# Attention in a fused adaLN, attention and mixture-of-experts kernel: groups unrolled, row maxima turned by TensorE through the exponential ring, two groups in one output bank, maxima six pairs ahead

**Trace summary.** The page is one execution under the profiler, slowest core; times in us unless marked ns, Lnnn a source line. Parts: engine busy times, 40 slices in busy tenths (PEclk is TensorE's granted clock), DMA queues, the critical chain, the costliest instruction groups (busy, mean ns, idle before and its releaser), DMA issues.

```text
span 359.4 us, 5694 instructions
## 1 busy us (share of the span) xinstructions
PE 313.1 (87%) x1759; PEld 164.8 (46%) x1759; DVE 234.3 (65%) x408; ACT 169.5 (47%) x312; POOL 97.5 (27%) x100
## 2 busy tenths in 40 slices
PE   7799969978894988988898898889998879999991
PEld 4342334323331333333333333334554569999991
DVE  6746886876892767977887797877375732223231
ACT  1014215755672756777677677767561111111110
POOL 6442595639970000000000000000010662232222
PEclk9599995998996989999999999999999899999998
DMA  7618526565339051454245235303030417501100
GB/s 226 224 34 262 130 44 235 147 198 161 92 108 239 10 162 43 121 161 133 40 153 160 64 101 161 118 14 107 3 117 0 166 52 227 177 30 46 35 25 25
DMA packets 27131, 40.88 MB, mean 114 GB/s; under 512 B 5669, under 2 KB 18757, under 8 KB 26986
## 3 DMA queue, kind: packets, MB, share of 16 engines
q1 hardware_dynamic: 24826, 33.70, 30.9%
q0 software_dynamic: 2288, 6.96, 6.4%
HBM read 30.28 MB, written 10.53 MB: 114 GB/s over the span
## 4 chain that ended last, share of the span: by engine, by line
PE 40%; DVE 21%; SPq 19%; DMA 9%; issue 7%; ACT 1%; POOL 1%; DVEq 0%; POOLq 0%; ACTq 0%
SPq L356 18%; DVE sb_negmax L764 13%; DMA sb_qx<-sb_shift_rows 8%; PE max_pair L1377 8%; PE bank L1392 8%; PE bank L1127 5%; PE bank L1135 4%; PE max_pair L1115 2%; PE bank L1039 2%; DMA mod_scratch<-sb_experts 1%; PE max_pair L1010 1%; DVE sb_negparts L772 1%; PE max_pair L1155 1%; PE bank L1338 1%; PE max_pair L1182 1%
## 5 line engine op out<-in xcount | busy, mean ns | idle before, releaser
L764 DVE TENSOR_REDUCE sb_negmax<-max_pair 128x2 f32<-128x1024 f32 x128 | 150.7, 1219 | 43.4 <-PE max_pair L1115 42.7
L630 ACT ACTIVATE sb_probs<-bank 128x512 f32<-128x512 f32 x256 | 137.3, 602 | 68.8 <-PE bank L1127 67.5
L1127 PE MATMUL bank<-sb_qx,sb_kx 64*128 64x512 f32 x256 | 98.5, 478 | 24.3 <-DMA sb_qx<-sb_shift_rows 24.2
L1127 PEld LDWEIGHTS bank<-sb_qx,sb_kx 64*128 64x128 f32 x256 | 41.9, 195 | 97.3 <-ACT sb_probs L630 72.1
L1115 PE MATMUL max_pair<-sb_kx,sb_qx 62*128 62x512 f32 x256 | 66.2, 463 | 4.6 <-DVE sb_attn L793 2.3
L1135 PE MATMUL bank<-sb_probs,sb_vs 128*9 128x512 f32 x512 | 70.1, 621 | 0.0
L522 POOL TENSOR_TENSOR sb_rstd<-sb_rstd,sb_minus_half 128x4 f32<-128x4 f32 x2 | 2.1, 1028 | 172.0 <-DVE sb_rstd L706 172.0
L1115 PEld LDWEIGHTS max_pair<-sb_kx,sb_qx 62*128 62x128 f32 x256 | 30.1, 198 | 23.7 <-DVE sb_negmax L764 12.2
L1377 PE MATMUL max_pair<-sb_attn,sb_experts 128*128 128x128 f32 x256 | 29.8, 276 | 0.6 <-DVE sb_attn L964 0.6
L1377 PEld LDWEIGHTS max_pair<-sb_attn,sb_experts 128*128 128x128 f32 x256 | 29.5, 192 | 1.0 <-issue 0.7
L1392 PE MATMUL bank<-sb_experts,sb_late 128*128 128x256 f32 x128 | 29.0, 380 | 0.0
(11 more groups left out here) (166 smaller groups left out, 286.6 us busy)
## 6 DMA issues: line engine op xcount, KB each, us to landing
sb_experts<-w_in SPq DMA_DIRECT2D x16, 1024.0 KB, 5.8
sb_qx<-qx_scratch SPq DMA_DIRECT2D x32, 128.0 KB, 4.8
sb_kx<-kx_scratch SPq DMA_DIRECT2D x32, 64.0 KB, 4.7
sb_qx<-sb_shift_rows SPq DMA_DIRECT2D x128, 2.0 KB
qx_scratch<-sb_experts POOLq DMA_DIRECT2D x3, 512.0 KB, 4.4
routed_scratch<-sb_experts POOLq DMA_DIRECT2D x1, 1040.0 KB, 7.2
sb_probs<-routed_scratch SPq DMA_DIRECT2D x8, 130.0 KB, 2.3
sb_x<-x_in SPq DMA_DIRECT2D x2, 512.0 KB, 4.4
```

What stands on the lines that cost most here:

```text
L630: nc.scalar.activation(probs[:, j % 2, i, :], exp_bank[EXP_RING[G * j + i]][:], ACT.Exp, scale=SCALE).then_inc(exp_done, 1)
L764: nc.vector.tensor_reduce(negmax[:, buf, :, i, j], max_pair[turn][:], AX_X, ALU.max, negate=True).then_inc(slot_taken, 1)
L1127: nc.tensor.matmul(exp_bank[EXP_RING[n]][:], kx[rows_h, slot, j * P:(j + 1) * P].bitcast(F32R), qx[rows_h, slot, i // HALVES, :].bitcast(F ...
```

**Timings so far.**

| | before |
|---|---|
| median of 3 runs | 361.13 us (360.64 to 362.47) |
| the profiled execution | 361.12 us, span 359.4 us |
| PE / DVE / ACT / POOL busy | 313.1 / 234.3 / 169.5 / 97.5 us |
| mean granted TensorE clock | 0.944 |
| PE waiting for the shift rows' DMA (L1127) | 24.2 us |

**Computes.**

```python
# x (2, 512, 256), D = 256, 32 query heads, 8 key and value heads, head size 8
mod = (silu(c) @ wmod).reshape(2, 6, 1, 256)      # sa, ca, ga, sb, cb, gb
h = layernorm(x) * (1 + ca) + sa
Q, K, V = h @ Wq.T + bq, h @ Wk.T + bk, h @ Wv.T + bv
Q, K = rope(Q), rope(K)                           # K, V serve 4 query heads each
w = softmax(Q @ K.T / sqrt(8))                    # per head 512 x 512
x = x + ga * ((w @ V) @ Wo.T + bo)
h = layernorm(x) * (1 + cb) + sb
x = x + gb * moe(h)                               # top-1 gate, 8 experts, capacity 128, 256 -> 1024 -> 256, GELU
```

**Modification.** The groups are written out on every engine in place of the loops. The split maxima are turned by one TensorE transpose into a bank of the exponential ring (as a tile of its own, ahead of the last exponential tile of a group's second step), ScalarE copies them to SBUF, and two DMAs in place of eight bring them to the query operand. Two groups share one output bank: the values are laid out with zeros, so that a product writes 18 rows with one group's 9 in use, and the copy, the turn and the division come once in two groups. The copy of each group's values on VectorE is gone. The maxima of a group end with the first step of the group before it, so that its shift is made three steps before it is needed.

```diff
-    SHIFT_DMAS = HALVES * P // 32
+    WIDE = 2 * (HD + 1)
...
         xres = sb("x", [P, NT, D], F32)
-        vx = sb("vx", [P, NG, TB * (HD + 1)], F32)
-        vs = sb("vs", [P, SLOTS, TB, HD + 1], F32)
+        vx = sb("vx", [P, NG * TB * WIDE + HD + 1], F32)
...
         expert_no = sb("expert_no", [P, NT, E], F32)
         g_work = sb("g_work", [P, 2, NT, E], F32)
         g_one = sb("g_one", [P, 8, NT], F32)
         onehot = sb("onehot", [P, NT, E], BF16)
         gate_e, is_top = g_work[:, 0], g_work[:, 1]
...
@@ -268,35 +268,41 @@
         block = ctx.enter_context(nc.Block())
 
 
-        AHEAD = PAIRS * TB + PAIRS * TB // 2
-        TURNED = 2 * PAIRS
-
-        def first_slot(g):
-
-            return AHEAD if isinstance(g, int) and g == 0 else (PAIRS * TB + 1) * g + AHEAD - 1
-
-        def max_slot(g, j, i):
-
-            if isinstance(g, int) and g == 0:
-                return PAIRS * j + i
-            if isinstance(g, int) and g == 1 and j < TB // 2:
-                return PAIRS * (TB + j) + i
-            from_g = g - 2 if j < TB // 2 else g - 1
-            step = (j + 2) % TB
-            late = 0 if step < 2 or (isinstance(from_g, int) and from_g == 0) else 1
-            return first_slot(from_g) + PAIRS * step + i + late
-
-        def turned_slot(g):
-
-            if isinstance(g, int) and g >= NG - 2:
-                return max_slot(NG - 1, TB - 1, PAIRS - 1) + g + 4 - NG
-            return first_slot(g + 1) + TURNED
-
-
-
-
-        TURNS = (NG - 4) // SLOTS
-
+        AHEAD = TB - 1
+        TURN_AT = (1, 2)
+
+
+        slot_no_of, tile_no_of = {}, {}
+
+        def next_slot(key):
+            slot_no_of[key] = len(slot_no_of)
+
+        def next_tile(key):
+            tile_no_of[key] = len(tile_no_of)
+
+        def maxima_of(g, j):
+            n = g * TB + j + TB + AHEAD
+            return n // TB, n % TB
+
+        for n in range(TB + AHEAD):
+            for i in range(PAIRS):
+                next_slot(("max", n // TB, n % TB, i))
+        for g in range(NG):
+            for j in range(TB):
+                if maxima_of(g, j)[0] < NG:
+                    for i in range(PAIRS):
+                        next_slot(("max", *maxima_of(g, j), i))
+                for i in range(G):
+                    next_tile(("exp", g, j, i))
+                    if (j, i) == TURN_AT and g + 1 < NG:
+                        next_tile(("shift", g + 1))
+                if j == 1 and g > 0 and g % 2 == 0:
+                    next_slot(("out", g // 2 - 1))
+        next_slot(("out", NG // 2 - 1))
+
+        def exps_taken_to(g, j):
+
+            return tile_no_of["exp", g, j, G - 1] + 1
 
 
         @block.sync
...
-            def load_shift(buf, u):
-
+            def load_shift(g):
+
+                n = PARTS * PAIRS * TB
                 for h in range(HALVES):
-                    rows_h = qx[BASE[h] + SHIFT_ROW:BASE[h] + BROWS, u, :, :].rearrange(
-                        "a i (q r t) -> a r (i q) t", q=TB, r=P // 32)
-                    for r in range(P // 32):
-                        from_row = 32 * r + h * PARTS * PAIRS * TB
-                        sp.dma_start(rows_h[:, r], shift_rows[from_row:from_row + PARTS * PAIRS * TB, buf, :]
-                                     ).then_inc(shift_in[u], 16)
+                    sp.dma_start(qx[BASE[h] + SHIFT_ROW:BASE[h] + BROWS, g % SLOTS, :, :].rearrange(
+                        "a i (q t) -> a (i q) t", q=TB), shift_rows[h * n:(h + 1) * n, g % 2, :]
+                        ).then_inc(shift_in[g % SLOTS], 16)
...
+            load_shift(0)
+
+            def period(g):
+                if g + 3 < NG:
+                    if g > 0:
+                        sp.wait_ge(tile_filled, tile_no_of["exp", g - 1, TB - 1, G - 1] + 1)
+                    if g + 3 == 6:
+                        sp.wait_ge(rows_in_dram, 1)
+                    if g + 3 == HKV:
+                        sp.wait_ge(rows_in_dram, 2)
+                    if g + 3 == HKV + 6:
+                        sp.wait_ge(rows_in_dram, 3)
+                    load_group(g + 3, (g + 3) % SLOTS)
+                if g + 1 < NG:
+                    sp.wait_ge(tile_taken, tile_no_of["shift", g + 1] + 1)
+                    load_shift(g + 1)
+                if g == HKV:
+                    sp.wait_ge(rows_in_dram, 4)
+                if g < 2 * (E - 1):
+                    chunk = wbuf[:, g * CHUNK:(g + 1) * CHUNK]
+                    if g % 2:
+                        sp.dma_start(chunk.rearrange("p (t d) -> p t d", t=FT), w2_v[g // 2]).then_inc(w_in[1], 16)
+                    else:
+                        sp.dma_start(chunk.rearrange("p (c f) -> p c f", c=DC), w1_v[g // 2]).then_inc(w_in[0], 16)
...
             copy_rotated(4)
             copy_rotated(5)
 
...
+            def save_shift(g):
+
+                act.wait_ge(tile_filled, tile_no_of["shift", g] + 1)
+                if g >= 2:
+                    act.wait_ge(shift_in[(g - 2) % SLOTS], 16 * HALVES * ((g - 2) // SLOTS + 1))
+                nc.scalar.copy(shift_rows[:, g % 2, :],
+                               exp_bank[tile_no_of["shift", g] % 3][0:PARTS * G * TB, 0:P]).then_inc(tile_taken, 1)
+
+            def save_o(pair):
+
+                act.wait_ge(pv_done, 2 * TB * (pair + 1))
+                nc.scalar.copy(osb[:], o_bank[:]).then_inc(o_saved, 1)
+
+            for g in range(NG):
                 for j in range(TB):
                     for i in range(G):
-                        act.wait_ge(b_done, 16 * g + 4 * j + i + 1)
-                        if i == 0 and not (v == 3 and isinstance(it, int) and j < 2):
-                            act.wait_ge(pv_done, 4 * g + j - 1)
-                        nc.scalar.activation(probs[:, j % 2, i, :], exp_bank[EXP_RING[G * j + i]][:], ACT.Exp,
-                                             scale=SCALE).then_inc(exp_done, 1)
-                        if (j, i) == (0, 2) and not (v == 3 and isinstance(it, int)):
-                            save_o(4 * g)
-
-            def save_o(steps):
-
-                act.wait_ge(pv_done, steps)
-                nc.scalar.copy(osb[:], o_bank[:]).then_inc(o_saved, 1)
-
-            period(-1, 3)
-            with act.Fori(0, TURNS) as it:
-                for v in range(SLOTS):
-                    period(it, v)
-            for v in range(3):
-                period(TURNS, v)
-            save_o(4 * NG)
+                        n = tile_no_of["exp", g, j, i]
+                        act.wait_ge(tile_filled, n + 1)
+                        if i == 0 and TB * g + j >= 2:
+                            act.wait_ge(pv_done, TB * g + j - 1)
+                        nc.scalar.activation(probs[:, j % 2, i, :], exp_bank[n % 3][:], ACT.Exp,
+                                             scale=SCALE).then_inc(tile_taken, 1)
+                        if (j, i) == TURN_AT and g + 1 < NG:
+                            save_shift(g + 1)
+                        if (j, i) == (0, G - 1) and g > 0 and g % 2 == 0:
+                            save_o(g // 2 - 1)
+            save_o(NG // 2 - 1)
...
-            def take_max(slot, turn, buf, j, i):
-                dve.wait_ge(slot_filled, slot + 1)
-                nc.vector.tensor_reduce(negmax[:, buf, :, i, j], max_pair[turn][:], AX_X, ALU.max,
+            def take_max(g, j, i):
+                n = slot_no_of["max", g, j, i]
+                dve.wait_ge(slot_filled, n + 1)
+                nc.vector.tensor_reduce(negmax[:, g % 2, :, i, j], max_pair[n % 2][:], AX_X, ALU.max,
                                         negate=True).then_inc(slot_taken, 1)
 
-            def split_max(g, buf):
-
-                dve.wait_ge(slot_taken, max_slot(g, TB - 1, PAIRS - 1) + 1)
-                whole = negmax[:, buf].rearrange("p h i j -> p h (i j)")
+            def split_max(g):
+
+                dve.wait_ge(slot_taken, slot_no_of["max", g, TB - 1, PAIRS - 1] + 1)
+                if g == 1:
+                    dve.wait_ge(first_turned, 1)
+                elif g > 1:
+                    dve.wait_ge(tile_filled, tile_no_of["shift", g - 1] + 1)
+                whole = negmax[:, g % 2].rearrange("p h i j -> p h (i j)")
                 hi, lo = (negparts[:, :, a].rearrange("p h i j -> p h (i j)") for a in range(PARTS))
                 nc.vector.tensor_copy(hi.bitcast(F32R), whole).then_inc(neg_hi, 1)
                 dve.wait_ge(neg_hi, g + 1)
                 nc.vector.tensor_tensor(lo, whole, hi, ALU.subtract).then_inc(neg_done, 1)
 
-            def turn_shift(g, buf, slot, turn):
-
-                dve.wait_ge(neg_done, g + 1)
-                if slot is not None:
-                    dve.wait_ge(shift_in[slot], 16 * SHIFT_DMAS * turn)
-                nc.vector.transpose(shift_rows[:, buf, :],
-                                    negparts[:].rearrange("p h a i j -> p (h a i j)")).then_inc(shift_saved, 1)
-
-            def copy_v(g, u):
```

(295 more changed lines are left out.)

43 lines of the change are left out of this document (21 added, 22 removed).

**Effect.** Run time went down by 9.1%.

| | before | after |
|---|---|---|
| median | 361.8 us (360.64 to 364.82) | 329.33 us (328.26 to 330.19) |
| ratio after to before | | 0.909, 95% interval 0.902 to 0.916 |
| span of the profiled execution | 359.4 us | 326.5 us |
| PE / DVE / ACT / POOL busy | 313.1 / 234.3 / 169.5 / 97.5 us | 303.2 / 229.2 / 165.5 / 98.1 us |
| mean granted TensorE clock | 0.944 | 0.974 |

What follows compares the result with a forecast made beforehand. VectorE was to bound a group at 10.2 us, plus 0.8 us making 11.0; 14 periods then take 154 us instead of 187.9, gaining 34 us, less 4 us given back: 361 - 30 = 331 us, range 320 to 344.

Steps and rivals of the forecast that it cites:

- The shift leaves the circle: Steady groups: maxima ending three steps before their group starts take SyncE's issues and the landing off the 12.47 us circle.
- VectorE as the new bound: Steady groups: VectorE, relieved of some 0.5 us of work a group, bounds the period at about 10.2 us.
- 0.8 us for coupling: Steady groups: 0.8 us added because TensorE, in order between VectorE and ScalarE, won't keep VectorE full; 11.0 us a group.
- 14 periods: First group to fifteenth: 187.9 us before, 154 us at 11.0 us a group, a gain of 34 us.
- 4 us given back for early groups: Early groups: 4 us taken off the gain, without a row of its own, for whatever else slowed them.
- Nothing changes behind attention: Everything behind attention: no change in time, so the kernel takes 361 - 30 = 331 us.
- The strongest rival: Ring's extra tile and maxima's double buffer lock three engines, over 13.5 us a group, say 365 us; slower given 0.03.

**Why the prediction was right in its time, and wrong in what bounds the new period.**

**The main cause.** The kernel got 33 us faster because each group no longer waits for its shift rows. Before, a group's first exponential tiles waited for eight DMAs that SyncE issued one after the other at 0.65 us each, behind maxima that could only be finished once the group ahead had started: a closed circle of 12.47 us a group, up to 16.8 us in early groups, where one landing took 5.8 us in place of 1.66. TensorE's matmuls waited 24.2 us for these DMAs before and not at all after, and over the 14 periods from the first group's start to the fifteenth's its idle time fell from 24.8 to 1.4 us. It was also busy 9.5 us less, 7.0 us of that in the first six periods, where its mean granted clock rose from 0.87 to 0.95. In the finished kernel the number of issues is the larger part of it: with eight DMAs put back and all else kept it took 355.0 us against 329.3, with four 332.4, while undoing the earlier maxima alone gave 333.6. Undoing both gave 414.3. The parts aren't additive, as they lie on one circle, which costs nothing until it is longer than the 10.9 us that a group's tiles take.

The other parts of the change were not undone one by one. The traces bound two of them. The kernel before has itself a full group written out behind its loop, and that one took 12.38 us where those in the loop took 12.47, so the unrolling gives about 0.1 us a group. After the change the stretch from one shift to the next is 11.2 us where it holds an output's turn and 10.6 us where it doesn't, so turning the output half as often gives about 0.3 us a group, some 4 us in all (an estimate).

The two DMAs are there because TensorE turns the maxima: it gives whole rows of 128 columns, where VectorE's turn gave four column blocks of 32, each needing DMAs of its own. The Trainium skill says the same of VectorE ("VectorE: DVE Perf Modes", The three transpose paths): its transpose works in separate 32 x 32 blocks, and a full one is TensorE's or a DMA's. The kernel before agrees: its turned rows lay in four blocks of 32, brought by four DMAs for each half. VectorE's turn took 0.21 us and was not the cost; the eight issues behind it were, 5.2 us.

**The shift leaves the circle.** The prediction read from the chain that SyncE's issuing and the last landing close the circle, and that the change takes them off it. Right. But it put the earlier maxima first and gave the issues no share of their own, and the earlier maxima alone do little: with the earlier maxima and eight DMAs the kernel took 355.0 us, which can't be told from before (ratio 0.960 to 1.008), as its issues started 5.4 to 5.9 us behind the group's start against 6.1 before.

**VectorE as the new bound, 10.2 us a group, plus 0.8 us for coupling.** VectorE was busy 10.0 us a group, and the sum of 11.0 us is close to the 10.91 us measured, but the bound is another. Halving VectorE's reduction (1.22 to 0.69 us) left the period at 10.92 us. Shortening the exponential by 0.21 us as well took 0.21 us off the step. The bound is a second circle: the values product (0.98 us), the exponential tile behind it (0.43), its exponential on ScalarE (0.60), which frees the bank that the last tile ahead of the next values product needs (0.49), and some 0.1 us of hand-overs, 2.6 us. With the short exponential of 0.39 us the same sum gives 2.4, and 2.38 was measured. The trace of after shows it without any experiment in the last group, where there are no maxima at all and the step is still 2.60 us. This is its chain of waits:

```profile
226.86 0.98 PE bank L1140 x8
227.85 0.48 PE bank L1114 x2
228.33 0.59 ACT sb_probs L648
...
228.97 0.49 PE bank L1114
229.46 0.98 PE bank L1140 x8
```

With maxima in between, TensorE fills the same 2.6 us with other matmuls, and the chain shows only TensorE: a tile takes 0.5 us in either timeline, but the chain books only what lies behind the modelled end of the matmul before it. The allowance of 0.8 us for "coupling" hit the size of a bound that wasn't looked for: four steps of 2.6 us and the turns could have been summed from the kernel before, whose undisturbed steps took 2.6 to 2.7 us.

**14 periods, and 4 us given back for early groups.** Right in the sum: the 14 periods took 155.0 us where 154 were foretold. Of the allowance, 2.3 us of slower early periods stayed (155.0 against 14 x 10.91 = 152.7), and the last two groups took 0.8 us more. Halving the reductions took 6 us off the head, which the prediction hadn't looked at: ahead of the first group VectorE is the bound.

**Nothing changes behind attention.** Right: from the last values product's end on, 88.4 us became 88.7.

**The strongest rival, that the ring of three banks locks the engines.** The ring does lock TensorE and ScalarE together, but at 10.9 us a group, where 13.5 would have been needed to lose the gain.

The sum came out at 331 us against 329.3 measured because the saving is set by the old period and the new one, and the new one was right within 0.1 us for a wrong reason.

**What to carry to other kernels.**

When a small transfer closes a loop between engines, count its issues before its bytes: here each DMA held the issuing queue for 0.65 us, eight of them cost 23 to 26 us more than two in the whole kernel, and four only 3 us. Lay the source out so that one DMA takes whole rows, even if a second engine has to turn the data; and compare the length of the loop with the work that can hide it, as below that length savings are worth nothing and above it each microsecond is paid in every turn of the loop. A bound found by adding busy times isn't yet the bound: look in the trace for a stretch where the suspected engine has nothing to do, and see if the step is any shorter.

**What the runs showed of the hardware.**

- SyncE's issue of a DMA took 0.61 us plus 0.04 us to the next, for 2 KB each, against 1.66 us from the last issue's start to its landing in the steady groups: issuing eight took three times as long as landing one. In early groups single landings took up to 5.8 us before the change. The Trainium skill has that spreading DMAs over engines saves only issue time, "which is usually small relative to the DMA itself" ("DMA: Bandwidth & Descriptors", Issuing engines are not separate DMA queues). For DMAs this small the measurement decides, and it isn't small.
- In the run with eight DMAs and later maxima TensorE waited 3.6 us in each steady group, and behind these waits it worked at the lower of its two clock levels: the granted clock was 0.50 over the first 3.9 us of one such period, the values product took 1.84 us and one step later 0.98 us. With eight DMAs alone the waits were 0.8 to 1.0 us, and the granted clock stayed at 1.00. A wait as long as the first is paid again in the work behind it, up to 2.2 us a group (16.8 us where the circle alone gave 14.6; that the clock is all of the 2.2 us was not tested).
- Four values products, written to rows 0, 32, 64 and 96 of one bank, took 0.98 us together at a granted clock of 1.00, and doubling the rows that each writes, from 9 to 18, left that unchanged (0.98 us before and after).
